# Decayed inputs made by ScalarE head by head, VectorE's round put in another order, and the slots of both picks in one product

## The edit

`mx_decayed` goes from VectorE, one product of 128x256, to ScalarE, four activations of 128x64 with a head's decay as the scale; units 0 and 1 are made at the end of the round before, and units 2 to 5 each one unit ahead or more. In VectorE's round the next sequence's statistics (`norm_stats(l + 1, 0)`) and the neighbour products of the skip go from the round's end to its beginning, the latter into the round after; both taps run after unit 7's decay; the sums into the gate go from the next round's beginning to this one's end, and TensorE's last shift with them; `mx_finish` and `mx_rates` go ahead of unit 3's output. In the slots, each region's base is put into the running count `cum`, so that one product and one sum serve both picks. Statistics of all sequences are counted in a new order (`NORMS`).

```diff
                     mx_conv(c, 0, (lambda q: l0_logits(n, q)) if units else None)
                 if l0:
                     l0_transpose(l)
-                if gate:
-                    mx_shift(n - 1, STEPS - 1)
                 if units:
                     mx_unit(n, 0)
                     mx_segments(n, 1)
@@ -739,6 +742,8 @@
                 if conv:
                     mx_gram(c, 0)
                     mx_gram(c, 1)
+                if units and conv:
+                    mx_shift(n, STEPS - 1)
...
-            def mx_decayed(n, u):
-
-                d, c, _ = unit(u)
-                v.wait_ge(ea_r, n + 1)
-                v.wait_ge(xdt_r, 4 * n + 4)
-                v.wait_ge(st_mm, 6 * n + u - 1)
-                v.tensor_tensor(heads(xdd[:, u % 2, :]), heads(xdt[n % 2][:, d, c, :]),
-                                ea[n % 2][:, 4 + d, c, :].unsqueeze(2).to_broadcast([P, HEADS, HDIM]),
-                                ALU.mult).then_inc(xdd_r, 1)
...
-            def mx_gate(n):
+            def mx_gate_sum(n):
                 q = n % 2
                 v.wait_ge(nbs_r, 2 * n + 2)
                 v.wait_ge(sh_mm, 6 * n + 6)
                 for ct in range(CT):
                     v.tensor_tensor(skip[q][:, ct, :], skip[q][:, ct, :], y_ps[ct][:], ALU.add).then_inc(ya_r, 1)
+
+            def mx_gate(n):
+                q = n % 2
                 v.wait_ge(pj_mm, n)
                 v.wait_ge(sq_r, 2 * n)
                 v.wait_ge(cv_r, 8 * n + 8)
...
-                def ahead(u):
-
-                    if not units:
-                        return
-                    if u < STEPS - 2:
-                        mx_decayed(n, u)
-
                 if gate:
                     mx_gate(n - 1)
                 if units:
                     mx_state(n, 0)
-                    ahead(1)
                     mx_decay(n, 1)
                 if conv:
                     route_picks(c)
+                if units:
+                    mx_neighbours(n, 0)
+                    mx_neighbours(n, 1)
                 if l0:
                     l0_clamps(l)
+                if n < B - 2:
+                    norm_stats(l + 1, 0)
 
                 if units:
                     mx_state(n, 1)
-                    ahead(2)
                     mx_decay(n, 2)
+                if conv:
+                    mx_dt(c)
                 if gate:
                     mx_mean(n - 1)
                 if l0:
@@ -1094,32 +1091,27 @@
                 if units:
                     mx_carried(n, 2)
                     mx_state(n, 2)
-                ahead(3)
                 if units:
                     mx_decay(n, 3)
                 if l0:
                     l0_softplus(l)
-                if conv:
-                    mx_dt(c)
-
+                if gate:
+                    mx_finish(n - 1)
+                if conv:
+                    mx_rates(c)
                 if units:
                     mx_carried(n, 3)
                     mx_state(n, 3)
-                    ahead(4)
                     mx_decay(n, 4)
                 if l0:
                     l0_gatelogs(l)
                 if conv:
-                    mx_rates(c)
                     mx_inputs(c, 0)
                     mx_inputs(c, 1)
-                if gate:
-                    mx_finish(n - 1)
 
                 if units:
                     mx_carried(n, 4)
                     mx_state(n, 4)
-                    ahead(5)
                     mx_decay(n, 5)
                 if l0:
                     l0_recur(l)
...
                     mx_state(n, 5)
-                    ahead(6)
                     mx_decay(n, 6)
                 if conv:
                     mx_prefix(c)
                 if l0:
                     l0_residual(l)
                     norm_stats(l, 1)
-                if conv:
-                    mx_taps(c, 0)
                 if n == B - 1:
                     plan_experts()
                     plan_bases()
 
                 if units:
                     mx_carried(n, 6)
-                    ahead(7)
                     mx_decay(n, 7)
                 if conv:
+                    mx_taps(c, 0)
                     mx_taps(c, 1)
-                if n < B - 2:
-                    norm_stats(l + 1, 0)
-                if conv:
-                    mx_neighbours(c, 0)
-                    mx_neighbours(c, 1)
                 if n == B - 1:
                     plan_tiles()
...
                     mx_mask(c, 1)
                 if l0:
                     l0_rest(l)
+                if units and conv:
+                    mx_gate_sum(n)
+                if l0:
                     mx_steps(l + 1)
                     l0_logits(l)
                 if conv:
-                    mx_decayed(c, 0)
                     mx_decay(c, 0)
                 if n == B - 1:
...
             def last():
 
+                mx_gate_sum(B)
                 mx_gate(B)
...
-                then(route, at, v.tensor_tensor(both[:], picks[0][:], picks[1][:], ALU.add))
+                then(route, at, v.tensor_tensor(both[:], picks[:, 0, :, :], picks[:, 1, :, :], ALU.add))
                 then(route, at, v.tensor_reduce(picked[:], both[:].rearrange("p t e -> p e t"), AX.X, ALU.add))
 
             def route_slots(b):
@@ -1215,12 +1202,10 @@
 
                 v.wait_ge(rank_mm, b)
                 then(route, at, v.tensor_tensor(cum[:], cum[:], picked[:], ALU.add))
-                then(route, at, v.tensor_tensor(pos[:], l0b_ps[:, 0:NT * E].rearrange("p (t e) -> p t e", e=E),
-                                                over_t(region[:], NT), ALU.add))
-                for k in range(TOP):
-                    then(route, at, v.tensor_tensor(score[:], picks[k][:], pos[:], ALU.mult))
-                    then(route, at, v.tensor_reduce(posf[:, k, :], score[:], AX.X, ALU.add))
-                then(route, at, v.tensor_copy(slot[:], posf[:]))
+                then(route, at, v.tensor_tensor(both_at[:], l0b_ps[:, 0:NT * E].rearrange("p (t e) -> p t e", e=E).unsqueeze(1)
+                                                .to_broadcast([P, TOP, NT, E]), picks[:], ALU.mult))
+                then(route, at, v.tensor_reduce(posf[:], both_at[:], AX.X, ALU.add))
+                then(route, at, v.tensor_scalar(slot[:], posf[:], float(CENTRE * P), None, ALU.add))
                 then(route, at, v.tensor_scalar(xr[:, :, D], xr[:, :, D], float(TOP * S), None, ALU.add))
                 then(route, at, v.tensor_copy(xr[:, :, D + 1], low[:, 0, :]))
...
+            def mx_decayed(n, u):
+
+                d, c, _ = unit(u)
+                s.wait_ge(xdt_r, 4 * n + 4)
+                s.wait_ge(ea_r, n + 1)
+                s.wait_ge(st_mm, 6 * n + u - 1)
+                for h in range(HEADS):
+                    own = slice(h * HDIM, (h + 1) * HDIM)
+                    one = act(xdd[:, u % 2, own], xdt[n % 2][:, d, c, own], ACT.Copy, scale=ea[n % 2][:, 4 + d, c, h:h + 1])
+                one.then_inc(xdd_r, 1)
...
@@ -1553,6 +1552,7 @@
                     mx_squares(n - 1, 1)
                 if units:
                     mx_decay(n, 1)
+                    mx_decayed(n, 2)
...
@@ -1563,21 +1563,25 @@
                     exponentials()
                 if units:
                     mx_decay(n, 2)
+                    mx_decayed(n, 3)
                 if l0:
                     l0_exp1(l)
-
+                if n < B - 2:
+                    norm_apply(l + 1, 0)
+
+                if conv:
+                    mx_dt(c)
                 if units:
                     mx_decay(n, 3)
+                    mx_decayed(n, 4)
                 if conv:
                     mx_conv(c, 2)
                     mx_conv(c, 3)
                 if l0:
                     l0_exp2(l)
-                if conv:
-                    mx_dt(c)
-
                 if units:
                     mx_decay(n, 4)
+                    mx_decayed(n, 5)
                 if l0:
                     l0_y(l)
                     l0_exp3(l)
@@ -1616,8 +1620,9 @@
                     exponentials()
                 if conv:
                     mx_decay(c, 0)
+                    mx_decayed(c, 0)
+                    mx_decayed(c, 1)
                 if n < B - 2:
-                    norm_apply(l + 1, 0)
                     l0_xnT(l + 1)
 
             def last():
...
@@ -1777,6 +1783,8 @@
                 units, gate, conv, l0 = n >= 1, n >= 2, n < B, n < B - 1
                 c, l = n + 1, n + 1
 
+                if n < B - 2:
+                    norm_rstd(l + 1, 0)
                 if l0:
                     l0_round(l)
...
@@ -1812,8 +1820,6 @@
                 if n == B - 1:
                     scatter_padding()
 
-                if n < B - 2:
-                    norm_rstd(l + 1, 0)
 
```

More of the change, by code:

```diff
@@ L33 @@
 REGION = B * S // P + 1
+CENTRE = E * REGION // 2 - REGION // 2
 IDLE = E * REGION
@@ L55 @@
 PLAIN = INNER + DIRECT * P
```

(41 more changed lines are left out.)

## What the kernel has to compute

```python
xn = layernorm(x);  x = x + gated_log_scan(xn) + fp8_matmul(xn)          # layer 0
xn = layernorm(x)
zxbcdt = xn @ in_proj_w.T                                                # layer 1, mixer
xBC = silu(conv4(xBC));  dt = softplus(dt + dt_bias)
A_cs = cumsum(A * dt within a chunk of 128)
Y_diag = einsum('bcln,bcsn,bhcls,bcshp->bclhp', C, B, exp(segsum(A)), x * dt)
decay_states = exp(A_cs[..., -1:] - A_cs)
states = einsum('bcln,bhcl,bclhp->bchpn', B, decay_states, x * dt)       # x * dt times decays
Y_off  = einsum('bcln,bchpn,bhcl->bclhp', C, carried(states), exp(A_cs))
y = shift(Y + xh * D);  y = y_fw + y_bw + x_og * (x_og @ fc_D_w.T + D)
yg = y * silu(z);  mixer = (yg * rsqrt(mean(yg * yg) + eps) * norm_w) @ out_proj_w.T
top_w, top_i = top_k(softmax(xn @ gate_w), 2)                            # layer 1, experts
x = x + mixer + sum over the two picks of top_w * (silu(xn @ w1[e]) * (xn @ w3[e])) @ w2[e]
```

## Where the time went without the edit

| what | value |
|---|---|
| time, median of 3 | 696.83 us |
| profiled execution, its time and span | 696.67 us, span 694.7 us |
| PE (TensorE matmul) busy | 554.0 us, 80% |
| DVE (VectorE) busy | 492.4 us, 71% |
| ACT (ScalarE) busy | 349.9 us, 50% |
| POOL (GpSimd) busy | 335.3 us, 48% |
| chain that ended last, by engine | PE 52%, DVE 30%, ACT 7%, issue 7% |
| mean granted TensorE clock | 0.911 of full speed |

### Profiler output for the unedited kernel

One profiled execution on the slowest core, in us unless ns is written; L12 is line 12 of the kernel. 1 busy time (PEld: TensorE's weight loads), 2 busy tenths in 40 slices (PEclk: granted clock), 3 DMA queues, 4 the chain that ended last, 5 costly groups with the idle time before them and its releaser, 6 DMA issues.

```text
span 694.7 us, 11528 instructions
## 1 busy us (share of the span) xinstructions
PE 554.0 (80%) x3065; PEld 399.3 (57%) x3066; DVE 492.4 (71%) x1259; ACT 349.9 (50%) x679; POOL 335.3 (48%) x428
## 2 busy tenths in 40 slices
PE   3058677989889987997997998899597999999910
PEld 1035554766677666675675666667466566666600
DVE  3857768797897898789689788876963444444447
ACT  3626665576457457647645745634421555555400
POOL 4724724540951653284085155334620467766734
PEclk9559888899989999999999999999898999999965
DMA  6300000000000010000000001300110222222155
GB/s 201 81 0 1 31 1 0 32 2 0 17 17 1 0 33 1 1 31 1 1 14 20 1 1 51 162 10 24 32 32 1 64 76 78 77 74 76 50 186 178
DMA packets 33646, 28.84 MB, mean 42 GB/s; under 512 B 7855, under 2 KB 30769, under 8 KB 33344
## 3 DMA queue, kind: packets, MB, share of 16 engines
q1 hardware_dynamic: 28992, 19.20, 9.6%
q0 software_dynamic: 4608, 9.07, 4.0%
HBM read 17.03 MB, written 11.75 MB: 41 GB/s over the span
## 4 chain that ended last, share of the span: by engine, by line
PE 52%; DVE 30%; ACT 7%; issue 7%; POOL 1%; DMA 1%; DVEq 0%; POOLq 0%; ACTq 0%; SPq 0%
PE bank L475 16%; PE bank L776 9%; PE bank L793 5%; DVE front L972 4%; PE bank L404 3%; DVE x_all L1328 3%; PE bank L785 2%; DVE score L1221 2%; PE bank L558 2%; PE bank L602 2%; DVE mm_ L1002 2%; DVE st L848 2%; PE bank L586 1%; PE bank L764 1%; PE bank L578 1%
## 5 line engine op out<-in xcount | busy, mean ns | idle before, releaser
L475 PE MATMUL bank<-uT_hi,wc 128*128 128x512 f32 x256 | 88.6, 451 | 16.7 <-DVE w_in L994 7.9
L1847 POOL DMA_INDIRECT pairs<-zs,to_row x72 | 71.5, 993 | 28.5 <-issue 26.7
L1834 POOL DMA_INDIRECT slots<-xr,slot x64 | 67.4, 1054 | 17.4 <-issue 17.4
L1286 DVE TENSOR_TENSOR xqr<-magic,bank 128x256 f32<-128x256 f32 x72 | 30.3, 421 | 61.7 <-ACT magic L1642 60.7
L776 PE MATMUL bank<-work,xnT 128*128 x144 | 73.8, 594 | 0.0
L1717 POOL TENSOR_TENSOR xqr<-xqs,magic 128x512 f32<-128x512 f32 x8 | 10.2, 1273 | 124.4 <-DVE magic L874 124.4
L475 PEld LDWEIGHTS bank<-uT_hi,wc 128*128 128x128 f32 x256 | 49.5, 199 | 29.2 <-DVE w_in L994 8.5
L1535 ACT ACTIVATE bank<-bank 128x512 f32<-128x512 f32 x64 | 37.4, 584 | 43.4 <-PE bank L541 43.2
L1002 DVE SCALAR_TENSOR_TENSOR mm_<-bank,gm 128x512 f32<-128x512 f32 x64 | 43.9, 685 | 19.5 <-ACT bank L1535 19.3
L1642 ACT ACTIVATE magic<-bank 128x256 f32<-128x256 f32 x72 | 27.7, 384 | 56.5 <-PE bank L776 56.5
L573 PE MATMUL bank<-state,front 128*128 128x256 f32 x96 | 32.7, 425 | 17.4 <-DVE yo L1012 17.1
(11 more groups left out here) (244 smaller groups left out, 1492.3 us busy)
## 6 DMA issues: line engine op xcount, KB each, us to landing
xe<-slots SPq DMA_DIRECT2D x72, 66.0 KB, 1.8
x_all<-in_x SPq DMA_DIRECT2D x8, 256.0 KB, 5.3
work<-in_w SPq DMA_DIRECT2D x1, 2048.0 KB, 7.8
wc<-pairs SPq DMA_DIRECT2D x4, 512.0 KB, 5.5
out<-x_all SPq DMA_DIRECT2D x8, 256.0 KB, 2.6
pairs<-zs,to_row POOLq DMA_INDIRECT x72, 2.5
slots<-xr,slot POOLq DMA_INDIRECT x64, 2.3
work<-in_w SPq DMA_DIRECT2D x1, 1024.0 KB, 9.9
```

The lines of the kernel that those rows point to most:

```text
L475: mm = nc.tensor.matmul(ps[:], one, u[:, first + k:first + k + S], start=(part == 0 and k == 0), stop=(part == 2 and k == len(w) - 1))
L1834: g.indirect_dma_start(slots_d, bass.IndirectOffsetOnAxis(ap=slot[:, k, j:j + 1], axis=0), xr[:, j, :], None).then_inc(scattered, 16)
L1847: g.indirect_dma_start(pairs_d, bass.IndirectOffsetOnAxis(ap=to_row[:, n, :], axis=0), ye[:, n, :], None, bounds_check=B * S * TOP - 1, oo ...
```

## A guess before measuring

TensorE (51.81 of 60 us busy) and VectorE (50.92) were taken to alternate as limit; 5.6 us off VectorE's path, about 1 given back, half the rest: 2.5 to 3 us in 8 rounds, 22 us, so 675 us, range 660 to 692.

## Measured

The edit saved 3.5% of the run time.

The changed kernel took 671.86 us, the median of 4 runs (670.54 to 672.95), against 695.93 us before: 24.1 us less, ratio 0.9648, 95% interval 0.9612 to 0.9684. The profiled execution took 672.95 us, with a span of 670.8 us.

A forecast was written before the change was run, and what follows sets the result against it.

The forecast's parts named there:

- the round's end: VectorE's late stretch before the masks: loses statistics, some 1.2 us with aggregation, and two neighbour products of 0.74 us per round.
- the second mask: Given back per round: with both taps late, it waits for a SiLU and a Gram product, about 1 us.
- the slots: VectorE, quantising to skip products: one product of 1.10 us and its sum of about 0.2 us go each round.
- the decayed inputs: VectorE, inputs times dt to masks: three of six 523 ns operations lie there, so 1.6 us a round goes.
- way to a slower kernel: ScalarE's four operations (1.9 us) delay awaited work; three such per round cost 5.8 us, near 715 us; slower 0.08.
- ScalarE's time: 24 added small operations a round at up to 484 ns: at most 11.6 us, ScalarE at 48 of 60; it fits.
- the halving: Half of the rest becomes round time, capped by TensorE's 51.81 us and ScalarE's new work: 2.5 to 3 us a round.
- the rates: Moving steps, rates and output sums earlier in VectorE's round: the prediction's account gave this move nothing.

## Review

### Why the prediction was right in its sum and wrong in several of its parts

The forecast was 675 us, 660 to 692; the kernel took 671.86 us, 24.1 us less than before. The main cause is VectorE's new order: what TensorE waits for is no longer behind work that nobody waits for. With the whole change but the decayed inputs, which were put back on VectorE, the kernel took 668.24 us, 0.9576 of before; with the decayed inputs alone made by ScalarE, 709.64 us, 1.0179 of before. Of what is left, the two parts of the new order cost 14.7 and 9.3 us when each was put back alone, and the slots 7.6. In five rounds TensorE's waits fell from 33.3 to 16.5 us and the rounds from 291.4 to 274.1.

Rounds at the same granted clock, 1.00, show the parts best. A round took 58.3 us before and 54.3 after the change. It took 55.7 us with the round's end put back, 56.6 with the steps, rates and output sums put back, 54.8 to 54.9 with two products for the slots, and 54.3 to 54.6 with the decayed inputs back on VectorE.

- **Right in size, only in part in its way: the round's end.** The forecast took about 2.7 us of statistics and neighbour products off VectorE's way to the masks and gave 1 us back for the second mask, as both taps run late. With the round's end put back as it was, taps included, the kernel took 686.54 us, 14.7 more, or 1.8 us in each of 8 rounds (1.4 in a round at clock 1.00). But what came back is mainly TensorE's wait for unit 6's output, 0.3 to 11.2 us in five rounds: VectorE makes it behind the first tap, three operations of 2.29 us. The wait for the masks came back with 2.5 us. The forecast had the taps' move as a cost alone, so that its size came out is partly luck. The cost is there too: VectorE stood idle 0.34 and 0.55 us ahead of the two masks in one round of the changed kernel.
- **Too high, the slots.** The forecast took a product of 1.10 us and a sum of 0.2 us away, 1.3 us a round. With two products again VectorE's stretch from the count to the skip products is 0.98 us longer, a round 0.6 us, and the kernel took 679.50 us, 7.6 more, of which eight rounds of 0.6 us account for 4.8. The product had run beside GpSimd's rounding and ended 0.05 us after it. The new product reads the ranks from PSUM and takes 0.22 us beside the same rounding; the slot conversion and a copy behind it now take 0.76 and 1.12 us (0.30 and 0.17 before), which is why less than 1.3 us was saved. The Trainium skill, "SBUF — State Buffer", section "Who interferes with whom", says that VectorE and GpSimd share a pair of ports that one of them holds for a whole instruction, and that a VectorE operation contends with a GpSimd one that reads SBUF when both its inputs lie in SBUF; for the product the trace agrees: 1.07 us with both inputs in SBUF, 0.22 us with one in PSUM. Two inputs in SBUF are not the only case here, as the conversion and the copy read one each.
- **Wrong: the decayed inputs.** The forecast put three of the six between the inputs times dt and the masks, 1.6 us a round. In VectorE's list of before only one stands there, unit 5's, 0.82 us in one round. Put back on VectorE, they cost TensorE 4.8 us of waits in five rounds, 1.0 us a round. But on ScalarE, as four small operations each, one set stood ahead of a pre-activation whose bank TensorE needs: it started 0.95 us later, and TensorE waited 0.7 us in each round. The net was nothing, or a small loss. The forecast had this mechanism, as its way to a slower kernel, at 0.08 and 5.8 us a round; it happened at one place of the round, not three. (Its 715 us does not follow from that: 5.8 us in 8 rounds less its gain of 22 gives about 721.) ScalarE's time itself was overrated: 335 ns for 64 columns, and four in 1.04 us, against a bound of 484 ns each. The Trainium skill, "ScalarE: Activation LUTs", section "What ACT_TABLE_LOAD costs", gives 280 ns and 0.833 ns a column for one operand read by pointer, and 93 ns of overlap between neighbours; by that 64 columns take an estimated 333 ns, and the trace agrees.
- **Wrong in its reason: the halving.** The forecast let half of the 4.6 us a round turn up, which is 2.3 and not the 2.5 to 3 that it went on with, because TensorE's own work and ScalarE's load would cap it. Neither did. With one call of ScalarE moved behind two pre-activations, and ScalarE as busy as before (40.09 of 53.5 us in one round, 38.42 of 54.3 in the changed kernel), the kernel took 663.82 us, 8.0 less. What held the round was a place in the order. The named parts were worth less by themselves: taken back they cost 14.7, 7.6 and -3.6 us, 18.7 in all, against 22 forecast and 37 without the halving.
- **Missed: the rates.** The forecast gave nothing to the steps, the rates and the output sums, which moved from the stretch between TensorE's projections and VectorE's inputs times dt to earlier idle or slack. Put back alone they cost 9.3 us (681.16 us); in the steady round 2.3 us, as TensorE's waits for the inputs and the recurrence come to 11.9 us in five rounds, from none. They had stood in the chain of before as dt, 0.91 us, with 0.57 us of issue ahead of it.

So the sum came out with some luck: named parts that were worth less than forecast, and one at 9.3 us that was not in it. The four parts add up to 28.0 us by these times, more than the 24.1 of the whole, and to about 20 us by the ratios to the kernel before in the same session; the times come from two sessions on the chip, the intervals are each 0.3 to 0.7% to either side, the granted clock differs between the runs, and a wait that one part removes can come back at another.

### What to carry to other kernels

When an engine in a lockstep round is called the limit, list what the engine that bounds the round waits for, wait by wait: each wait names the operation to bring forward, and whatever stands ahead of it without being waited for can go later or earlier. Moving work to an engine with idle time can be worth nothing if it is put ahead of an operation that somebody waits for: with 192 small operations moved to ScalarE the new order took 671.86 us, without them 668.24, and with them but one call a round placed behind the pre-activations 663.82 (the intervals of the last two overlap). Price each part of a change on its own before adding them up, and compare rounds at the same granted clock.

### What the runs showed of the hardware

- A VectorE operation on 32 columns took 1.07 us where GpSimd's 1.28 us rounding ran, ending 0.05 us after it, and a copy of 4 columns took 1.12 us in the same place; the shortest records of the same operations are 0.19 and 0.17 us. The busy time of a small VectorE operation can be a wait for GpSimd, and here removing the operation handed that wait to the next ones.
- Over five rounds TensorE's granted clock was lower where its waits were longer: 0.99 to 1.00 with waits of 14.4 to 20.0 us, 0.97 and 0.98 with 24.5 and 25.5, 0.96 with 33.3 and 0.94 with 34.9. The last is the kernel with the decayed inputs alone on ScalarE; over its span the clock was 0.891 (0.911 before), and TensorE was busy 566.3 us in place of 554.0 with the same work. Waits alone do not tell the clock: in one round of that kernel, after a wait of 1.52 us for the inputs times dt, a matmul of 512 columns took 0.77 us, and in another round after the same wait 0.48. What lowers the clock was not tried.
